# Attention and expert layer on one core: gate scores and routing of the next input computed inside the attention loop, and the row scatter issued ahead of the row fetch

## What was changed

The gate weights get a tile of their own (`wg`, high and low halves side by side), and the v projection shrinks from 264 to 256 columns. The gate scores of b+1 are computed at step 16 of the loop by 32 small matmuls (`gate`), read by one VectorE reduction (`gate_out`) in place of eight ScalarE copies, and routed at steps 17, 20, 21 and 23. The q/k projection's first four units swap their PSUM banks to make room, with waits on the readers of those banks. On GpSimd the scatter of b+1 comes directly after the loop, then the first four fetches, the two roots, and the other four fetches. `keep_positions` moves from step 18 to step 16. (The splitting of the weights at the start of the program is changed to match and is left out here.)

```diff
...
     QK_AT = 17
+    GATE_AT, RANKS_AT = XT_AT + 2, 20
     RES_AT = XN_AT + T
     assert RES_AT < XT_AT and XT_AT + 2 < QK_AT
+    assert (QK_AT - RANKS_AT - 1) * 24 // (QK_AT - STEPS) in range(6, 9)
     WIN = 3 * W
...
         wqk_h, wqk_l = sb("wqk_h", [P, DC, 2 * D], F16), sb("wqk_l", [P, DC, 2 * D], F16)
-        wvg_h, wvg_l = sb("wvg_h", [P, DC, D + E], F16), sb("wvg_l", [P, DC, D + E], F16)
+        wv_h, wv_l = sb("wv_h", [P, DC, D], F16), sb("wv_l", [P, DC, D], F16)
+        wg = sb("wg", [P, DC, 2, E], F16)
         wo = sb("wo", [P, DC, D], F32)
...
-        QB, VB = MB, SB
+        QB, VB = [MB[1], MB[0], *[MB[u % 2] for u in range(2, 8)]], SB
...
             return SB[par] if k >= SCORES_FREE and k % 2 == 0 else TB[par]
+        def rank_bank(b):
+            return MB[1] if b else OB[0]
...
         qk_ps, qk_hi, qk_lo = count("qk_ps", 8), count("qk_hi", 8), count("qk_lo", 8)
-        v_ps, v_ev, sc_ev = count("v_ps", T), count("v_ev", T), count("sc_ev", T)
+        v_ps, v_ev = count("v_ps", T), count("v_ev", T)
+        gate_ps, sc_ev = count("gate_ps", 1), count("sc_ev", 1)
         onehot = count("onehot", 6)
...
-            def fetch(b, last):
-                pool.wait_ge(kept.sem, kept.at(b, 1))
-                pool.sem_inc(passed, 1)
-                for sent in y_st:
-                    pool.wait_ge(sent.sem, sent.at(b + 1, 0))
+            def fetch(b, t0):
+                if t0 == 0:
+                    pool.wait_ge(kept.sem, kept.at(b, 1))
                     pool.sem_inc(passed, 1)
-                pool.wait_ge(res_in.sem, res_in.at(b, 16))
-                pool.sem_inc(passed, 1)
-                for t in range(T):
+                    for sent in y_st:
+                        pool.wait_ge(sent.sem, sent.at(b + 1, 0))
+                        pool.sem_inc(passed, 1)
+                    pool.wait_ge(res_in.sem, res_in.at(b, 16))
+                    pool.sem_inc(passed, 1)
+                for t in range(t0, t0 + TH):
                     nc.gpsimd.indirect_dma_start(out=res_r[:, t, :], out_offset=None, in_=ys_dram[:, :],
...
                         residual_b2(b + 1)
-                fetch(b, last)
+                if not last:
+                    send(b + 1)
+                fetch(b, 0)
                 for hf in range(2):
                     rstd_half(b, hf)
+                fetch(b, TH)
                 if not last:
                     residual_attn(b + 1)
-                    send(b + 1)
                 residual_mlp(b)
...
                 s = slice(hf * HALF, hf * HALF + HALF)
-                nc.vector.scalar_tensor_tensor(out=qk_l[:, o, s], in0=QB[u % 2][:, :], scalar=bqk[:, o:o + 1],
+                nc.vector.scalar_tensor_tensor(out=qk_l[:, o, s], in0=QB[u][:, :], scalar=bqk[:, o:o + 1],
                                                in1=qk_h[:, o, s], op0=ALU.add, op1=ALU.subtract).then_inc(qk_lo.sem, 1)
...
                 dve.wait_ge(qk_ps.sem, qk_ps.at(b, u + 1))
-                nc.vector.tensor_scalar(qk_h[:, o, hf * HALF:hf * HALF + HALF], QB[u % 2][:, :], bqk[:, o:o + 1], None,
+                nc.vector.tensor_scalar(qk_h[:, o, hf * HALF:hf * HALF + HALF], QB[u][:, :], bqk[:, o:o + 1], None,
                                         ALU.add).then_inc(qk_hi.sem, 1)
+            def gate_out(b):
+                dve.wait_ge(gate_ps.sem, gate_ps.at(b, 1))
+                nc.vector.tensor_reduce(sc[:, :, :], MB[0][:, 0:T * 2 * E].rearrange("p (t w e) -> p t e w", w=2, e=E),
+                                        AX.X, ALU.add).then_inc(sc_ev.sem, 1)
             def one_hot(b):
-                dve.wait_ge(sc_ev.sem, sc_ev.at(b, T))
+                dve.wait_ge(sc_ev.sem, sc_ev.at(b, 1))
                 nc.vector.tensor_reduce(mx8[:, 0, :], sc[:, :, :], AX.X, ALU.max).then_inc(onehot.sem, 1)
...
-            ranked = OB[0][:, 0:(T + 1) * E].rearrange("p (t e) -> p t e", e=E)
+            def ranked(b):
+                return rank_bank(b)[:, 0:(T + 1) * E].rearrange("p (t e) -> p t e", e=E)
...
-                nc.vector.tensor_tensor(cnt, ranked[:, T, :].unsqueeze(2).broadcast_to([P, E, E]),
+                nc.vector.tensor_tensor(cnt, ranked(b)[:, T, :].unsqueeze(2).broadcast_to([P, E, E]),
                                              full[:, :].unsqueeze(1).broadcast_to([P, E, E]), ALU.is_gt).then_inc(route.sem, 1)
...
                 nc.vector.scalar_tensor_tensor(out=oh2[:, 0:T, :], in0=tiles[:, 2:3, :].broadcast_to([P, T, E]), scalar=float(P),
-                                                    in1=ranked[:, 0:T, :], op0=ALU.mult, op1=ALU.add).then_inc(route.sem, 1)
+                                                    in1=ranked(b)[:, 0:T, :], op0=ALU.mult, op1=ALU.add).then_inc(route.sem, 1)
                 dve.wait_ge(route.sem, route.at(b, 6))
...
                 if not last:
-                    one_hot(b + 1)
                     maxima(b + 1, 0)
...
                             maxima(b + 1, 1)
-                    if u == 1 and not last:
-                        routing_tiles(b + 1)
                     if u in W1_STEPS and not last:
                         maxima(b + 1, 2 + W1_STEPS.index(u))
-                    if u == 2 and not last:
-                        routing_positions(b + 1)
-                    if u == 3 and not last:
-                        routing_experts(b + 1)
                 dve.wait_ge(y_in.sem, y_in.at(b, 16 * T))
...
                         c1_stage(b + 1)
-                    if k == LEAD:
+                    if k == GATE_AT:
                         keep_positions(b)
...
                                 qk_low(b + 1, third // 3)
+                        if k == GATE_AT:
+                            gate_out(b + 1)
+                        if k == GATE_AT + 1:
+                            one_hot(b + 1)
+                        if k == RANKS_AT + 1:
+                            routing_tiles(b + 1)
+                            routing_positions(b + 1)
+                        if k == RANKS_AT + 3:
+                            routing_experts(b + 1)
                 b_stage(b, last)
...
                 xn_low(0, u)
+            gate_out(0)
             for u in range(8):
...
                 act.wait_ge(qk_ps.sem, qk_ps.at(b, u + 1))
-                nc.scalar.activation(qk_h[:, o, hf * HALF:hf * HALF + HALF], QB[u % 2][:, :], ACT.Identity,
+                nc.scalar.activation(qk_h[:, o, hf * HALF:hf * HALF + HALF], QB[u][:, :], ACT.Identity,
                                      bias=bqk[:, o:o + 1]).then_inc(qk_hi.sem, 1)
...
                 act.wait_ge(v_ps.sem, v_ps.at(b, t + 1))
-                nc.scalar.activation(sc[:, t, :], VB[t % 2][:, D:D + E], ACT.Copy).then_inc(sc_ev.sem, 1)
                 nc.scalar.activation(v_a[:, t, :, 0:HD], VB[t % 2][:, 0:D].rearrange("p (h d) -> p h d", h=H),
...
                 o, hf = u % 4 // 2 * 2 + u // 4, u % 2
-                dst = QB[u % 2][:, :]
+                dst = QB[u][:, :]
                 f = slice(o * P, o * P + P)
...
                 if part == 0:
-                    if u >= 2:
-                        pe.wait_ge(qk_lo.sem, qk_lo.at(b, u - 1))
+                    if u == 0:
+                        pe.wait_ge(xT_l.sem, xT_l.at(b, 4))
+                    elif u == 1:
+                        pe.wait_ge(sc_ev.sem, sc_ev.at(b, 1))
+                    elif u == 3 and b:
+                        pe.wait_ge(route.sem, route.at(b, 6))
                     else:
-                        pe.wait_ge(xT_l.sem, xT_l.at(b, 3 + u))
+                        pe.wait_ge(qk_lo.sem, qk_lo.at(b, 1 if u == 3 else max(2, u - 1)))
                 if part < 2:
...
+            def gate(b):
+                pe.wait_ge(xT_l.sem, xT_l.at(b, 4))
+                for t in range(T):
+                    s = slice(t * P, t * P + P)
+                    both = MB[0][:, 2 * E * t:2 * E * t + 2 * E]
+                    for c in range(DC):
+                        nc.tensor.matmul(both, tr_h[:, c, s], wg[:, c].rearrange("p w e -> p (w e)"), start=c == 0, stop=False)
+                    for c in range(DC):
+                        mm = nc.tensor.matmul(both[:, 0:E], tr_l[:, c, s], wg[:, c, 0], start=False, stop=c == DC - 1)
+                mm.then_inc(gate_ps.sem, 1)
             def v_tile(b, t, first=False):
...
                 s = slice(t * P, t * P + P)
-                mm = triple(VB[t % 2][:, 0:D + E], [tr_h[:, c, s] for c in range(DC)], [tr_l[:, c, s] for c in range(DC)],
-                            [wvg_h[:, c] for c in range(DC)], [wvg_l[:, c] for c in range(DC)], True, True)
+                mm = triple(VB[t % 2][:, 0:D], [tr_h[:, c, s] for c in range(DC)], [tr_l[:, c, s] for c in range(DC)],
+                            [wv_h[:, c] for c in range(DC)], [wv_l[:, c] for c in range(DC)], True, True)
                 mm.then_inc(v_ps.sem, 1)
...
                 if not first:
-                    pe.wait_ge(r1.sem, r1.at(b - 1, T))
```

(30 more changed lines are left out.)

## The program it belongs to

```python
xn = layernorm(x)                                   # (8, 1024, 256)
# attention block: 16 heads of 16, window of 64 rows to either side
a = softmax(mask(q @ k.T / 4)) @ v @ Wo + bo        # q, k, v = xn @ Wq + bq, ...
h = layer_norm(a + xn, g1, b1)
attn_out = layer_norm(gelu(h @ W1 + c1) @ W2 + c2 + h, g2, b2)
# expert block: one of 8 experts for each row
scores = einsum('bsh,eh->bse', xn, gate_w)
chosen = argmax(scores, -1)
ffn_out = xn + expert_w[chosen] @ xn
out = x + attn_out + ffn_out
```

## Where the time went without the edit

| what | before |
|---|---|
| time, median of 3 | 1339.39 us (1338.49 to 1342.5) |
| profiled execution's own time | 1341.11 us |
| its span | 1339.4 us |
| busy: PE / PEld / DVE / ACT / POOL | 86% / 51% / 67% / 54% / 50% |
| granted TensorE clock, mean | 0.966 |
| chain that ended last | PE 57%, ACT 10%, DVE 8%, issue 8%, POOL 5%, DMA 2% |
| scatter on POOL (L538), 64 issues | 985 ns each; 65.8 us idle before them |
| fetch on POOL (L551), 64 issues | 1557 ns each; 18.4 us idle before them |
| idle of ACT before the GELU (L1109), released by "remote" | 29.5 us, 7 times, longest 4.5 us |
| gate score copies on ACT (L1026), 64 | 172 ns each |

### One profiled run, no edit

The page is one execution under the profiler, slowest core; times in us unless marked ns, Lnnn a source line. Parts: engine busy times, 40 slices in busy tenths (PEclk is TensorE's granted clock), DMA queues, the critical chain, the costliest instruction groups (busy, mean ns, idle before and its releaser), DMA issues.

```text
span 1339.4 us, 32163 instructions
## 1 busy us (share of the span) xinstructions
PE 1147.6 (86%) x11726; PEld 677.7 (51%) x11726; DVE 897.0 (67%) x2105; ACT 728.9 (54%) x1498; POOL 674.6 (50%) x856
## 2 busy tenths in 40 slices
PE   0636898899979998899988899799998999899887
PEld 0323445474537536474445646375364745375356
DVE  8564657576677757676676856677575766776455
ACT  1322776438563675538664485636764385635771
POOL 5410574517742575507743376505745187424861
PEclk9956999899999999999999999899998999999999
DMA  8594288234952369234963259433881349523010
GB/s 275 129 224 149 92 185 171 63 113 131 229 140 92 130 130 212 69 116 137 200 144 103 85 129 222 117 109 115 159 190 64 119 129 222 143 65 102 11 24 32
DMA packets 126231, 176.43 MB, mean 132 GB/s; under 512 B 11105, under 2 KB 95969, under 8 KB 122977
## 3 DMA queue, kind: packets, MB, share of 16 engines
q1 hardware_dynamic: 103168, 132.43, 34.8%
q0 software_dynamic: 22912, 41.95, 17.1%
HBM read 82.85 MB, written 85.07 MB: 125 GB/s over the span
## 4 chain that ended last, share of the span: by engine, by line
PE 57%; ACT 10%; DVE 8%; issue 8%; POOL 5%; DMA 2%; another core or an unknown queue 2%; SPq 0%; POOLq 0%; DVEq 0%; ACTq 0%
PE bank L1387 8%; PE bank L1273 7%; PE bank L1172 5%; PE bank L1173 5%; PE bank L1175 5%; PE bank L1265 4%; PE bank L1481 3%; PE bank L1478 3%; PE bank L1477 3%; DVE m_sb L763 3%; ACT pool L995 2%; PE bank L1240 2%; ACT pool L1054 2%; PE bank L1204 2%; ACT bank L1109 2%
## 5 line engine op out<-in xcount | busy, mean ns | idle before, releaser
L1054 ACT ACTIVATE pool<-bank 128x512 f32<-128x512 f32 x512 | 279.1, 599 | 91.1 <-PE bank L1273 88.7
L763 DVE TENSOR_REDUCE m_sb<-bank 128x2 f32<-128x384 f32 x512 | 259.6, 551 | 95.2 <-PE bank L1281 68.8
L500 POOL TENSOR_SCALAR_AFFINE_SELECT pool<-pool 128x512 f32<-128x512 f32 x256 | 190.7, 746 | 129.0 <-ACT pool L1054 87.8
L438 POOL TENSOR_TENSOR rs<-ve,neghalf 128x1 f32<-128x1 f32 x64 | 36.7, 574 | 315.3 <-DVE ve L840 270.6
L1265 PE MATMUL bank<-k_s,q_s 48*64 48x192 f16 x2048 | 95.8, 261 | 86.6 <-DVE m_sb L763 74.3
L1387 PE MATMUL bank<-pool,v_a 128*32 128x256 f32 (+2 forms) x2560 | 155.6, 335 | 12.9 <-POOL pool L505 9.6
L1040 ACT ACTIVATE xn<-bank 128x256 f32<-128x256 f32 x120 | 46.1, 384 | 191.6 <-PE bank L1175 180.4
L1273 PE MATMUL bank<-q_s,k_s 128*128 128x256 f16 (+1 forms) x1024 | 138.1, 274 | 11.0 <-ACT pool L1054 6.3
L855 DVE TENSOR_TENSOR pool<-bank,pool 128x512 f16<-128x512 f32 x128 | 88.1, 689 | 68.7 <-ACT pool L1068 55.0
L1109 ACT ACTIVATE bank<-bank,c1c 128x512 f32<-128x512 f32 x128 | 84.7, 662 | 85.8 <-PE bank L1175 50.9
L505 POOL TENSOR_SCALAR_AFFINE_SELECT pool<-pool 128x512 f32<-128x512 f32 x200 | 130.2, 651 | 0.0
(11 more groups left out here) (174 smaller groups left out, 2447.1 us busy)
## 6 DMA issues: line engine op xcount, KB each, us to landing
pair_dram<-pool SPq DMA_DIRECT2D x96, 256.0 KB
xn<-xs_dram SPq DMA_DIRECT2D x40, 384.0 KB, 3.8
ys_dram<-xn SPq DMA_DIRECT2D x120, 128.0 KB, 1.8
q_s<-pair_dram SPq DMA_DIRECT2D x32, 384.0 KB
k_s<-pair_dram SPq DMA_DIRECT2D x32, 384.0 KB
x_sb<-in_L_attn_x SPq DMA_DIRECT2D x8, 1024.0 KB, 6.5
res_dram<-in_L_attn_x SPq DMA_DIRECT2D x8, 1024.0 KB, 7.3
res_dram<-xn POOLq DMA_DIRECT2D x8, 1024.0 KB, 8.0
```

Source lines behind the costliest of these rows:

```text
L500: nc.gpsimd.affine_select(out=p, in_=p, compare_op=ALU.is_ge, fill=0.0, base=0, pattern=[[0, 4], [1, 2 * W]], channel_multiplier=-1).then_ ...
L763: nc.vector.tensor_reduce(m_sb[:, 4 * g + par:4 * g + 4:2, t], max_bank(j, par)[:, 0:2 * WIN].rearrange("p (h c) -> p h c", h=2), AX.X, AL ...
L1054: nc.scalar.activation(prob[:, (k + 2) % 3, par::2, :], score_bank(k, par)[:, :].rearrange("p (h q) -> p h q", h=2), ACT.Exp, scale=EXP_SC ...
```

## On the chip

Change in run time: +3.5%.

| what | before | after |
|---|---|---|
| time, median of 10 runs each | 1342.53 us (1338.49 to 1348.9) | 1389.25 us (1381.52 to 1394.16) |
| ratio to before, 95% interval | 1 | 1.0347 (1.0321 to 1.0372) |
| profiled execution's own time, its span | 1341.11, 1339.4 us | 1384.14, 1382.4 us |
| busy: PE / PEld / DVE / ACT / POOL | 86 / 51 / 67 / 54 / 50% | 84 / 50 / 65 / 52 / 49% |
| granted TensorE clock, mean | 0.966 | 0.957 |

What follows compares the result with a forecast made beforehand. TensorE was taken to bound most of a turn. Each of seven turns won 1.7 us in the MLP stage and 2 to 4 from the stall, less 2 added: about 2.5, 17 in all, 1322 us; 8 in 10 between 1300 and 1350.

Steps and rivals of the forecast that it cites:

- TensorE bounds the output projection stage: From 508 to 530 us TensorE is busy 20.84 of 22 us; it has room only in the MLP stage.
- The small operations taken out of the MLP stage win 1.5 to 2 us a turn: MLP stage: eighteen VectorE operations and nine rank matmuls leave; of TensorE's 2.25 us idle, 1.5 to 2 us are won.
- The 4 us stall in the MLP stage is a side effect of the scatter: MLP stage, at the scatter's end: ScalarE stands still 4.5 us, TensorE waits 4.0 us; read as the scatter's side effect.
- Even odds that the stall vanishes, so half of it counts as won: Stall vanishes if the scatter causes it and it does not return in the new place; about even odds, half of 4 us.
- The loop pays about 2 us: Attention loop: 32 gate matmuls cost TensorE 1 to 2 us, plus a wait for rows and the ranks; 2 added per turn.
- The wait for rows: Attention loop: the added gate matmuls wait for the transposed rows, perhaps 0.5 us.
- The v projection wins 0.2 us: v projection: it loses 8 of 264 columns, worth 0.2 us.
- Scatters and half of the fetches ahead of the first root cost about 3 us, mostly hidden: GpSimd before the first root: eight scatters and four fetches replace eight fetches, about 3 us more, mostly hidden in idle time.
- The way to slower: the stacked loads land late, and the stall comes back, 1352 us: 508 to 530 us, DMA full: scatter adds, q/k loads land 3 us later, first scores wait, stall returns: 1352 us; slower 0.27.

## Looking back

### Why the prediction was wrong

The main cause of the outcome is a train of eight indirect scatters, issued by GpSimd one every 1.27 us. TensorE's completions fall up to 8.6 us behind, and ScalarE and VectorE, and through them TensorE, stand still for 3 to 5 us at a time. The change moved that train from the MLP stage to the output projection stage. With everything else kept and the same bytes sent by a direct copy, the kernel took 1319.65 instead of 1389.25 us, and the stage 18.1 instead of 27.7 us. With all scatters indirect but a fetch between any two of them it took 1321.33 us.

Point by point:

- *TensorE bounds the output projection stage.* Right: it was busy 17.5 of 18.2 us there. Three engines hand each 128-row tile to each other, and a late completion stops all three. The train costs 9.6 us (27.7 against 18.1) there and 4.9 us in the MLP stage (76.8 us with the scatter put back late, 71.9 without it). With most of the other DMA traffic held back, 6.0 of the 9.6 us stayed. So by that one run the other traffic accounts for 3.6 us of the difference, and the tight chain for no more than about 1.1 us of it.
- *The small operations taken out of the MLP stage win 1.5 to 2 us a turn.* It fits: with the scatter put back in its old place in the order the stage took 76.8 us, against 78.3 before. The two stalls need not be equal, though. In the turn of input 2 the scatter starts 6.6 us into the stage there, without the wait for the routing, and 14.3 us into it before, and "remote" waits before GELU sum to 17.4 us instead of 29.5.
- *The 4 us stall in the MLP stage is a side effect of the scatter.* Right: it went with the scatter and came back with it, and is worth 4.9 us.
- *Even odds that the stall vanishes, so half of it counts as won.* This is the step that failed. It was priced at zero or at its old 4 us and averaged; it came back in full in every turn with a next input, at twice the price. The profile before had evidence to weigh it: ScalarE stood still from 547.0 to 551.5 us, the last of the scatters ended on GpSimd at 549.95, and the DMA share in those 4.6 us was 0.24. That speaks for the scatter and against a full queue, and so the new place had no reason to be free of the stall. Nothing there put the price at 9.6 us, but that TensorE was busy 20.84 of 22 us in the new place, with DMA full, should have been a warning. The sum is not even in line with this step: half of 4 us is 2 us, which gives 1.7 us a turn and 1327 us, while the 1322 us take 2 to 4 us for it.
- *The loop pays about 2 us.* It paid 3.9. The 32 gate matmuls all start within 0.8 us, but they wait for the last transposed rows (TensorE idle 0.93 us before the first of them in the turn of input 2), and step 16 of the loop grew by 1.7 us. In the new order of the PSUM banks the third q/k unit has the bank of the second and waits 1.33 us for VectorE to read it; with the ranks and the routing this made steps 20 and 21 longer by 1.6 us. The wait for rows was put at 0.5 us in the sum, the wait for the bank was left out of it.
- *The v projection wins 0.2 us.* About 0.1 us was seen (a stage of 18.1 us with the direct copy, 18.2 before).
- *Scatters and half of the fetches ahead of the first root cost about 3 us, mostly hidden.* The size is right: GpSimd took 17.5 us for eight scatters and four fetches, against 14.6 for eight fetches before. How much of it would be hidden without the stall no run shows. In the changed kernel GpSimd then waited 7.6 us for VectorE, because of the stall. The direct copies shorten the time to 11.9 us. With five scatters and five fetches ahead of the root (15.8 us) the stage took 18.2 us. In the last turn, which has no scatter, the stage fell from 18.5 to 14.3 us; with all eight fetches ahead of the root again it took 17.6, so 3.3 of the 4.2 us come from the split.
- *The way to slower: the stacked loads land late, and the stall comes back, 1352 us.* Half right. The first scores did not wait: the MLP stage took 71.9 us, as with the direct copy (72.0). The stall alone did it, and 1352 was too low by 37 us.

The two variants without the stall took 1319.65 and 1321.33 us, close to the 1322 us forecast. In part this is luck: with the stall wholly gone the terms give 3.7 us a turn (1.7 + 4 - 2) and 1313 us. The loop cost 1.9 us a turn more than its term, and the stall was worth 0.9 us more. Summed by turns of the two traces, six times +7.05, +3.9 in the first turn and -3.2 in the last give +43 us, the difference of the spans (1382.4 - 1339.4).

On a side effect of DMAs on TensorE, the Trainium skill's page "SBUF — State Buffer", section "SBUF: two separate sides", says that a DMA cannot be slowed by a compute operation "and vice versa". The trace agrees for the direct copy (17.33 us busy of 18.00 at a DMA share of 1.14), and differs for the train of indirect scatters, beside which TensorE's completions come up to 8.6 us late; there the measurement decides. Whether what is held up is TensorE's data, its instructions or its semaphore updates no run here shows.

### What to carry to other kernels

When several engines stop together with "remote" or "issue" as the releaser on a single core, look at what GpSimd issues at that time. Pair each read with its matmul by counting in program order: the nearest matmul before a late read is not the one that it waits for, and here that makes 7.7 us look like 3.5. A stall that follows a train of indirect scatters can go wherever the train goes, as it did here in both places, so price it in the new place, and dearer where DMA is already full (by one run here). Before moving such a train, spread it: here the same sixteen indirect DMAs in alternating order were worth 68 us (1389.25 to 1321.33) and turned a 3.5% loss into a 1.5% gain.

### What the runs showed of the hardware that was not expected

- Eight indirect scatters of 128 rows of 1 KB, one every 1.27 us, delay TensorE's completions by up to 8.6 us, in program order, and the delay is gone only 7.5 us after the last of them is issued. Eight direct copies of the same bytes, one every 0.54 us, do not; four indirect ones alternating with direct ones (one every 1.9 us) do not; eight at 3.2 us do not; and the train of eight indirect fetches at 1.86 us, in the kernel before, did not.
- The list's addresses do not matter (27.9 us with rows in order, 27.7 sorted). Other DMA traffic makes it worse (24.1 us without the last pair stores and loads, 27.7 with them; one run). Whether the pace of the scatters or the length of the unbroken train decides is open, as no run changed one of them alone.
- With such a stall the granted clock was 0.88 in the mean over the stage of that turn: 1.2 GHz from 534.4 to 541.2 us. TensorE had started no matmul from 532.8 us until the fall. Transposes that had taken 0.60 us in groups of four took 1.08 us then. The clock was 1.00 in the same stage before.
